# w2 summed in the head, and its ternary form made by VectorE between the chunks of the last conv1 stretch

**Trace summary.** How to read it: one execution, slowest core, us unless ns; L and a number is a source line. 1 busy time by engine, 2 the same in 40 slices (tenths; PEclk the granted TensorE clock), 3 DMA queues, 4 the chain that set the end, 5 groups by cost and what they waited for, 6 DMA issues and landing times. The chain is left out here.

```text
span 2899.2 us, 38156 instructions
## 1 busy us (share of the span) xinstructions
PE 2443.0 (84%) x12442; PEld 1696.9 (59%) x12442; DVE 2264.2 (78%) x4762; ACT 1274.3 (44%) x2181; POOL 1440.4 (50%) x1270
## 2 busy tenths in 40 slices
PE   4699988869999999899999988998888388999930
PEld 3355555435555666566666655555555388999930
DVE  5788888977888888888888888878886965666665
ACT  3444444445445554555455544444443133322245
POOL 1555555645555565555565556665562803333300
PEclk8799999989999999999999999999898798999965
DMA  8999989988989999999999999998895122111179
GB/s 265 387 348 338 355 334 339 362 295 312 351 336 353 352 354 346 323 346 348 341 354 360 338 349 331 353 342 329 314 337 195 33 86 64 55 52 52 44 288 406
DMA packets 279918, 831.07 MB, mean 287 GB/s; under 512 B 25932, under 2 KB 59724, under 8 KB 279252
## 3 DMA queue, kind: packets, MB, share of 16 engines
q0 software_dynamic: 165888, 604.05, 55.8%
q1 hardware_dynamic: 113876, 225.19, 22.1%
HBM read 743.67 MB, written 85.48 MB: 286 GB/s over the span
## 5 line engine op out<-in xcount | busy, mean ns | idle before, releaser
L503 POOL DMA_INDIRECT G<-pixel_pairs,quad_c x1152 | 1214.7, 1054 | 890.9 <-PE psT L1223 585.8
L995 DVE SCALAR_TENSOR_TENSOR G<-G,wts_c 128x256 f32<-128x256 f32 (+1 forms) x2304 | 1254.7, 612 | 159.2 <-DMA G<-pixel_pairs,quad_c 155.9
L1134 PE MATMUL psD<-ST,wconv 128*128 128x512 f32 x2304 | 1081.3, 614 | 0.0
L602 ACT ACTIVATE G<-G,wts_c 128x256 f32<-128x256 f32 x1152 | 490.2, 497 | 487.9 <-DVE G L995 487.7
L1134 PEld LDWEIGHTS psD<-ST,wconv 128*128 128x128 f32 x2304 | 437.0, 200 | 442.7 <-issue 441.7
L1223 PE MATMUL psT<-idn,G 128*128 128x128 f32 x2304 | 329.9, 290 | 212.1 <-ACT G L602 209.4
L661 ACT ACTIVATE ST<-psT 128x1024 f32<-128x1024 f32 x288 | 293.9, 1020 | 461.1 <-PE psT L1223 460.9
L1223 PEld LDWEIGHTS psT<-idn,G 128*128 128x128 f32 x2304 | 278.7, 149 | 290.8 <-ACT G L602 198.7
L1122 PE MATMUL psF<-pl,qw 128*128 128x256 f32 x1872 | 265.2, 296 | 42.0 <-DVE h1c L852 31.3
L1122 PEld LDWEIGHTS psF<-pl,qw 128*128 128x128 f32 x1872 | 241.3, 192 | 67.0 <-issue 44.8
L1103 PE MATMUL psA<-po,woff 128*64 128x512 f32 x864 | 267.4, 450 | 0.0
(11 more groups left out here) (203 smaller groups left out, 2323.2 us busy)
## 6 DMA issues: line engine op xcount, KB each, us to landing
xx<-in_x SPq DMA_DIRECT2D x56, 512.0 KB, 4.8
pixel_pairs<-yT SPq DMA_DIRECT2D x104, 256.0 KB, 6.1
G<-pixel_pairs,quad_c POOLq DMA_INDIRECT x1152, 6.7
x<-x1c SPq DMA_DIRECT2D x32, 512.0 KB, 5.3
h<-h1c SPq DMA_DIRECT2D x32, 512.0 KB, 10.9
out<-h SPq DMA_DIRECT2D x16, 1024.0 KB, 17.2
xf<-x SPq DMA_DIRECT2D x24, 640.0 KB, 9.3
area<-h SPq DMA_DIRECT2D x24, 640.0 KB, 4.1
```

Of the source, the lines that this page charges most:

```text
L503: pool.indirect_dma_start(out=G[:, i % RING, :], out_offset=None, in_=tbl[d.b].rearrange("y x q c -> (y x) (q c)"), in_offset=bass.Indirec ...
L602: act.activation(g, g, ACT.Copy, scale=wts_c[:, d.p, i:i + 1]).then_inc(d_scaled, 1)
L995: dve.scalar_tensor_tensor(g[:, 0:w], g[:, w:2 * w], wts_c[:, d.p, q * NG + i:q * NG + i + 1], g[:, 0:w], ALU.mult, ALU.add).then_inc(d_ma ...
L1134: ins = pe.matmul(psD[:, oc, :], wconv[:, t, k, oc * 128:(oc + 1) * 128], ST[:, k % 3, t, :], start=(k == 0 and t == 0), stop=(k == TAPS - ...
```

**Starting point.**

| what | value |
|---|---|
| time, median of 3 runs | 2911.25 us (2909.43 to 2911.72) |
| the profiled execution, its own time | 2900.94 us |
| its span | 2899.2 us |
| busy: TensorE, VectorE, ScalarE, GpSimd | 84%, 78%, 44%, 50% |
| mean granted TensorE clock | 0.929 |
| s = 4: first conv1 product of the stretch; last row of h1 mixed | 2233.95 us; 2379.56 us |
| GpSimd's ternary operations in s = 4, first start to last end | 2252.2 to 2315.8 us |
| one conv1 chunk late in s = 4: TensorE's products | 2342.67 to 2354.36 us |
| VectorE there: wait for ScalarE's rounded planes; wait for TensorE | 2.07 us; 0.54 us |
| VectorE in the last chunk of s = 4: wait for TensorE | 3.64 us |
| VectorE on 128 x 768 of w1: two comparisons, one subtraction | 0.67, 0.67, 0.96 us |
| VectorE on 128 x 768 of w1: the four mixing operations | 0.95, 0.55, 0.96, 0.95 us |
| VectorE: one sum, maximum or minimum of 128 x 768 | 0.94 us |
| head, 0 to 70 us: waits of VectorE | 9.71 us from 31 us on, 10.44 us from 46 us on |

**Task.**

```python
def ternary_quantize(w):
    w = w - w.mean()
    mx, mn = (w.max(), w.min())
    third = (mx - mn) / 3
    lo = mn + third
    hi = mx - third
    return jnp.where(w < lo, -1.0, jnp.where(w > hi, 1.0, 0.0)).astype(w.dtype)

q1 = ternary_quantize(w1)
out1 = jax.nn.relu(batchnorm(conv3x3(x, q1), gamma1, beta1))
q2 = ternary_quantize(w2)
out2 = batchnorm(conv3x3(out1, q2), gamma2, beta2)
return jax.nn.relu(out1 + out2)

# around it
x = x + _L0_conv_ref(_gn(x), w_off, b_off, w_conv)     # deformable
x = x + _L1_conv_ref(_gn(x), w1, gamma1, beta1, w2, gamma2, beta2)
```

**Change tried.** The loads of w2 in six parts, and their sums in chunks 4 and 5 of s = 3, are gone. In the head the whole of w2 is loaded into `wconv`, the memory of the deformable weights, which are then loaded only after w2 is summed; VectorE sums it in two halves, into a corner of `bn1_stats`. In s = 4 GpSimd does nothing any more. VectorE compares one part of six in each of the chunks 1 to 6, between `planes` and `planes_lo`, and mixes each half (`winograd_w2`) in chunks 4 and 7. The loop of s = 4 is written out in full.

```diff
...
 
             emit(0, 0, 0, True, False)
-            with eng.Fori(0, (NR - 1 - peeled) // 2) as j:
-                emit(2 * j + 1, j, 1, False, False)
-                emit(2 * j + 2, j + 1, 0, False, False)
+            if peeled < NR - 1:
+                with eng.Fori(0, (NR - 1 - peeled) // 2) as j:
+                    emit(2 * j + 1, j, 1, False, False)
+                    emit(2 * j + 2, j + 1, 0, False, False)
             for r in range(NR - peeled, NR):
...
 
             HW = NW // CT
+            wst2 = bn1_stats[:, CT - 1, NCH - 4:NCH, :].rearrange("p n s -> p (n s)")[:, 0:21].rearrange("p (m i) -> p m i", m=3)
+            w2_raw = wconv[:].rearrange("p t k o -> p (t k o)")
             x_all = G[:].rearrange("p s c -> p (s c)")[:, 0:CT * H * W].rearrange("p (t x) -> p t x", t=CT)
...
                 "p (t k j) -> p t k j", t=CT, k=TAPS)
             xo_flat = xo[:].rearrange("p q t h w -> p (q t h w)")
-            w2_part = [xo_flat[:, i * 3 * C:(i + 1) * 3 * C] for i in range(3)]
             zero_sb = pl[:].rearrange("p q t r w -> p (q t r w)")[:, 3000:3000 + 2 * C].bitcast(F32)
...
             z_stat = sem("z_stats_done")
             s_init = sem("init_steps")
-            s_lim, s_w2, s_w2l, s_w2p = sem("limits_ready"), sem("w2_step"), sem("w2_parts_loaded"), sem("w2_parts_summed")
-            s_tern, s_wtr, s_wrd = sem("ternary_done"), sem("w_sums_step"), sem("w_sums_turned")
+            s_w2, s_w2l, s_w2p = sem("w2_step"), sem("w2_parts_loaded"), sem("w2_parts_summed")
+            s_tern, s_tern2, s_wtr, s_wrd = sem("ternary_done"), sem("w2_mixed"), sem("w_sums_step"), sem("w_sums_turned")
             s_woff = sem("woff_split")
...
                             before = f.before()
                         emit(s, *now, *then, *just[0:2], before, just[2])
-                    walk(eng, at, 3 if 0 < s < NB - 1 else 5)
+                    walk(eng, at, 3 if 0 < s < NB - 1 else 7 if s == NB else 5)
 
...
                                  rows_of(x, o.b, o.y0, o.rows)).then_inc(o_load[o.p], 16)
 
-                def load_w2(p0):
-                    for p in range(p0, p0 + 3):
-                        t, y = p // 3, p % 3
-                        sp.dma_start(w2_part[y], w2.rearrange("(t c) k o -> c t (k o)", c=128)[:, t, y * 3 * C:(y + 1) * 3 * C]).then_inc(s_w2l, 16)
-
...
                         load_hz(r)
                     load_j(Chunk(0, 2, 1, 0, False, False))
+                    sp.dma_start(w2_raw, w2.rearrange("(t c) k o -> c t (k o)", c=128)).then_inc(s_w2l, 16)
                     sp.wait_ge(s_zero, 6)
...
                         if r == 4:
                             load_o(Chunk(1, 0, 0, 0, True, False))
+                    sp.wait_ge(s_w2p, 2)
                     sp.dma_start(wconv[:].rearrange("p t k o -> p t (k o)"),
...
                     if s == NB and f2 and not f2.last:
                         load_f(f2.after())
-                    if s == NB - 1 and d.first:
-                        hold(sp, o_tr, PT * NCH + CREDIT)
-                        load_w2(0)
-                    if s == NB - 1 and d.is_row(4):
-                        hold(sp, s_w2p, 3)
-                        load_w2(3)
                     if o2:
...
                 pool.memset(eps_t[:], EPS).then_inc(s_zero, 1)
 
-                def w2_ternary():
-                    pool.wait_ge(s_lim, 1)
-                    pool.wait_ge(s_wraw, 16)
-                    pool.tensor_scalar(above2, stage2, wall[:, 3:4], wall[:, 6:7], ALU.subtract, ALU.is_gt)
-                    pool.tensor_scalar(stage2, stage2, wall[:, 3:4], wall[:, 5:6], ALU.subtract, ALU.is_lt).then_inc(s_w2, 1)
-                    pool.wait_ge(s_w2, 1)
-                    pool.tensor_tensor(above2, above2, stage2, ALU.subtract).then_inc(s_w2, 1)
-                    pool.wait_ge(s_w2, 2)
-                    g = [above2.rearrange("p (t y i) -> p t y i", t=CT, y=3)[:, :, y, :] for y in range(3)]
-                    both, minus = (stage2.rearrange("p (t y i) -> p t y i", t=CT, y=3)[:, :, y, :] for y in range(2))
-                    pool.tensor_tensor(both, g[0], g[2], ALU.add).then_inc(s_w2, 1)
-                    pool.wait_ge(s_w2, 3)
-                    pool.tensor_tensor(minus, both, g[1], ALU.subtract)
-                    pool.tensor_tensor(g[1], both, g[1], ALU.add).then_inc(s_w2, 1)
-                    pool.wait_ge(s_w2, 4)
-                    pool.tensor_scalar(minus, minus, 0.5, None, ALU.mult)
-                    pool.tensor_scalar(g[1], g[1], 0.5, None, ALU.mult).then_inc(s_tern, 1)
-
                 def emit(s, z, o, d, f, o2, f2, j, j2, fp, jp):
-                    if s == NB and f.first:
-                        w2_ternary()
                     if not d:
...
                     if f and not d and f.last:
                         act.wait_ge(f_conv, 4 * NCH + FC)
-                        act.wait_ge(s_tern, 2)
+                        act.wait_ge(s_tern2, 4)
                         act.activation(qw[:].rearrange("p t k o -> p t (k o)"), above2.rearrange("p (t i) -> p t i", t=CT), ACT.Copy)
...
                     i.then_inc(s_woff, 1)
 
-                def weight_sums(part, raw):
+                def weight_sums(part, raw, wst=wst):
 
...
                     return dve.tensor_reduce(wst[:, 2, part:part + 1], raw, AX.X, ALU.min)
 
-                def weight_sums_ready(parts):
+                def weight_sums_ready(parts, wst=wst):
                     for m, op in enumerate((ALU.add, ALU.max, ALU.min)):
...
                     dve.sem_inc(s_tern, 1)
+
+                def compare_w2(part):
+                    if part == 0:
+                        dve.wait_ge(s_wraw, 16)
+                    raw, q = (m[:, part * 3 * C:(part + 1) * 3 * C] for m in (stage2, above2))
+                    dve.tensor_scalar(q, raw, wall[:, 3:4], wall[:, 6:7], ALU.subtract, ALU.is_gt)
+                    dve.tensor_scalar(raw, raw, wall[:, 3:4], wall[:, 5:6], ALU.subtract, ALU.is_lt).then_inc(s_w2, 1)
+                    dve.wait_ge(s_w2, 2 * part + 1)
+                    dve.tensor_tensor(q, q, raw, ALU.subtract).then_inc(s_w2, 1)
+
+                def winograd_w2(t):
+
+                    dve.wait_ge(s_w2, 6 * t + 6)
+                    g, raw = ([m[:, t * HW + y * 3 * C:t * HW + (y + 1) * 3 * C] for y in range(3)] for m in (above2, stage2))
+                    both, minus = raw[0:2]
+                    dve.tensor_tensor(both, g[0], g[2], ALU.add)
+                    dve.tensor_scalar(g[1], g[1], 0.5, None, ALU.mult).then_inc(s_tern2, 1)
+                    dve.wait_ge(s_tern2, 2 * t + 1)
+                    dve.scalar_tensor_tensor(minus, both, 0.5, g[1], ALU.mult, ALU.subtract)
+                    dve.scalar_tensor_tensor(g[1], both, 0.5, g[1], ALU.mult, ALU.add).then_inc(s_tern2, 1)
 
...
                     for r in range(4):
                         hz_stats(r)
+                    dve.wait_ge(s_w2l, 16)
+                    weight_sums(0, w2_raw[:, 0:HW], wst2).then_inc(s_w2p, 1)
                     dve.wait_ge(h_y, 3)
...
                     for r in range(4, 6):
                         hz_stats(r)
+                    weight_sums(1, w2_raw[:, HW:2 * HW], wst2).then_inc(s_w2p, 1)
                     jt_indices(j0, 0)
...
                         if z and z.last and k == (7 if d else 6):
                             norm_scale((0, z.b), sc0[:], bi0[:])
-                        if s == NB - 1 and k in (1, 3, 5) and (d.is_row(4) or d.is_row(5)):
-                            part = k // 2 + (3 if d.is_row(5) else 0)
-                            dve.wait_ge(s_w2l, 48 if d.is_row(4) else 96)
-                            weight_sums(part, w2_part[k // 2]).then_inc(s_w2p, 1)
-                            if part == 5:
-                                dve.wait_ge(s_w2p, 6)
-                                weight_sums_ready(6)
+                        if s == NB - 1 and k == 5 and d.is_row(5):
+                            weight_sums_ready(2, wst2)
                         if f2 and not d and k == 2:
                             planes(f2)
+                            if not f.first:
+                                compare_w2(f.r - 1)
                             planes_lo(s, f2)
+                            if f.is_row(4):
+                                winograd_w2(0)
+                        if s == NB and f.last and k == 2:
+                            winograd_w2(1)
                         if o2 and k == o_step(d, o2) + 1:
...
                     if s == NB and f.first:
                         weight_limits(1)
-                        dve.sem_inc(s_lim, 1)
                 head()
...
                 def turn_extremes(m):
                     pe.wait_ge(s_wtr, 2 * m + 1)
-                    pe.transpose(ps_w_row[m], wst[:, 1:3, 6], idn[:]).then_inc(s_wrd, 1)
+                    pe.transpose(ps_w_row[m], (wst2 if m else wst)[:, 1:3, 6], idn[:]).then_inc(s_wrd, 1)
 
                 def spread_limits(m):
```

(2 more changed lines are left out.)

**Effect.**

| | before | after |
|---|---|---|
| time, median | 2910.34 us (4 runs, 2907.57 to 2911.72) | 2856.72 us (4 runs, 2854.55 to 2861.72) |
| profiled execution, its own time | 2900.94 us | 2856.72 us |
| span | 2899.2 us | 2854.9 us |

A forecast was written before the change was run, and what follows sets the result against it. It took TensorE's 44.1 us of waiting in the last conv1 stretch to lie on the path, since the second convolution starts only afterwards. Sum: 2911 - 44 - 13 + 5 = about 2860 us, range 2849 to 2876.

The forecast's parts named there:

- The stretch of conv1 alone: Last conv1 stretch, s = 4: without GpSimd's part, TensorE's 44.1 us of waiting on the path goes; about 44 us back.
- the slow clock: Last conv1 stretch, TensorE after its pauses: 3 us less of slow clock.
- three stalled chunks: Last conv1 stretch: three of eight chunks stall; TensorE's waits for h1 rows given as 27.23 and 16.91 us.
- The comparisons: Three VectorE operations per chunk, 0.67, 0.67 and 0.96 us, in a 2.07 us wait; about 0.3 us a chunk on top.
- VectorE's slack: Last conv1 stretch: some 0.5 us a chunk, within which the comparisons' extra 0.3 us was to fall.
- The first mixing of weights: Last conv1 stretch, VectorE: about 3.4 us, larger than the slack; costs perhaps 2.5 us.
- The second: Second mixing, about 3.4 us of VectorE: falls into a wait of 3.64 us of the last conv1 chunk.
- catching up: Last conv1 stretch: one more microsecond of cost.
- The sums out of two deformable chunks: Chunks 4 and 5 of the last deformable stretch, together 134.7 us, lose the sums: about 12.8 us back.
- The head: Kernel start: loading w2's 2.36 MB costs 8.9 us at 265 GB/s, say 5 us; sums fall mostly into waits.
- The strongest way to a slower kernel: VectorE's stretching stays, so do the 44 us; new VectorE work and head outweigh 13 us: about 2928 us; slower 0.03.

**Why the prediction was right, point by point.**

The main cause: in the last stretch (s = 4, conv1 alone) GpSimd's eight instructions, which read SBUF, held most of VectorE's operations with two SBUF inputs beside them until the GpSimd instruction ended, and TensorE waited 44.1 us for the rows of h1. With that work moved to VectorE, s = 4 fell from 160.41 to 116.08 us. With GpSimd's work alone put back, s = 4 took 160.36 us and the kernel 2898.65 us; with the same GpSimd work done on memory that nobody reads, 167.35 us and 2905.68 us (one run). So it is the work beside VectorE that costs, and not the order of the data. That GpSimd's reading does it is shown by one more run, in which GpSimd only filled memory with zeros for 66 us: the planes kept their 0.684 us an operation, and the 25.1 us that s = 4 grew by went to the new comparisons and a halving, which have one SBUF input and which VectorE did not have there in before.

- The stretch of conv1 alone, forecast at 44 us back: 44.33 us measured. Its parts: TensorE's waits for rows of h1 went from 44.1 to 2.7 us. Its first products behind the two waits took 4.63 and 4.81 us in before, at a granted clock of 0.63 and 0.60, and 3.17 us in after, at 1.00; that is 3.1 us back, where 3 had been put down for the slow clock. The prediction spoke of three stalled chunks and gave the time of two. The third was not GpSimd's: TensorE waits 10.80 us before the first full chunk of the stretch, as in before (10.79).
- The comparisons, forecast at about 0.3 us a chunk: 0.02 us measured (4.57 instead of 4.55 us from planes to rounded parts). The term was mis-sized, because the three durations were added; each operation starts before the end that is shown for the one before it, so they follow each other at 0.59 and 0.71 us and fill the 2.07 us in which VectorE waited for ScalarE anyway. The sum did not rest on it, since the 0.3 us had been set within VectorE's slack.
- The first mixing of weights, forecast at 2.5 us on the path: 2.15 us of TensorE waiting. The second, forecast to vanish into the last chunk's wait of 3.64 us: TensorE did not wait for it, and VectorE's wait there shrank to 0.45 us. For catching up a microsecond had been put down; TensorE's only other wait for rows of h1 is 0.55 us.
- The sums out of two deformable chunks, forecast at 12.8 us back: 12.70 us between these two traces. With the sums put back alone, the two chunks took 132.18 us instead of 122.04, so this part is worth between 10 and 13 us.
- The head, forecast at +5 us: +4.15 us up to the end of chunk 0, and 2.95 us between the traces with and without the sums in the head. The sums themselves, 15 us of VectorE, fall into its waits: of 9.71 and 10.44 us, 5.86, 1.49 and 2.84 us are left around them. What is left to pay is the table, whose last rows land 3.97 us later: the DMA engines, 0.99 busy from 30 to 40 us, have the 2.36 MB of w2 to bring in beside it.
- The strongest way to a slower kernel, that VectorE's stretching was not GpSimd's doing, did not occur: the planes of a chunk take 2.48 to 2.50 us in all of s = 4.

The sum, 2860 us against 2856.72, is right for its reasons. One term was never in it: chunks 1 to 23, whose operations the change does not touch, took 9.76 us longer in the trace of after than in that of before. That is spread between executions, as far as the traces show: from chunk 7 to chunk 23 the trace of before took 1069.6 us, that of after 1077.0, and the four kernels of the experiments, with the same operations there, 1073.1 to 1076.5. The trace of before is the fastest of the six there, and that of after the slowest. The profiled execution of before was also 9.4 us under its median. The medians differ by 53.6 us; a comparison of the two traces alone would have put the gain at 44 us. That the executions of before without a trace spent those 9 us in these chunks is likely and not shown.

**What to carry to other kernels.**

An elementwise operation on GpSimd beside a busy VectorE is not free, even with spare time on GpSimd and nobody waiting for its result: look for VectorE operations of a known length that suddenly end together with a GpSimd instruction. Work that fits into an existing wait of the busier engine can be cheaper there (here 0.02 us a chunk for the comparisons, 2.15 us for the mixing that found no wait) than on an idle one (here 44 us). Sums that need only an input can stand where their engine waits; what they cost here was their load, 3 to 4 us in the head.

**What the runs showed of the hardware that was not expected.**

- Which VectorE operations GpSimd holds up depends on what GpSimd does. Beside instructions that read SBUF, operations with two SBUF inputs (planes) took 3.1 us instead of 0.69 in the mean, and up to 14.97; beside fills with zeros they took 0.684 us. Comparisons with one SBUF input were held by both, 16.07 us beside a reading instruction of 16.51 us, 4.38 us in the mean beside fills of 3.94 to 4.25 us. Operations with one input in PSUM (0.69 us) were held by neither, and nor were the batch-norm moments, which read one SBUF tile (0.69 us).
- Some operations right behind the start of a reading GpSimd instruction were not held: a comparison 0.26 us behind it (0.67 us), and planes 0.09 and 0.36 us behind it (0.71 and 0.68 us); planes 0.16 us behind it were held for 14.97 us. No run here has the reason.
- The form of w2 took GpSimd 63.3 us (eight instructions), and VectorE 13.9 us for the comparisons and 6.8 us for the mixing, beside which TensorE waited 2.7 us for rows of h1. Per column GpSimd's comparisons were about four times as long (15.9 us for 4608 columns, where VectorE needs 0.67 us for 768), so what they held up was held up long.
